# ScalarE fetches the rows of 60 steps one by one in place of 51, with 32 offsets to a load

### Which function is being tuned?

```python
feat = relu(node_features @ W_pool + b_pool)
msg = feat[src] * w[:, None]
neigh = jax.ops.segment_max(msg, dst, num_segments=N)
...
h = relu(rst / norm)
msg2 = h[src] * w[:, None]
neigh2 = jax.ops.segment_sum(msg2, dst, num_segments=N) / deg
out = relu(h @ W2_self + neigh2 @ W2_neigh + b2)
```

### What was edited?

From step 600 of the first phase on, and in the whole second phase, ScalarE issues 2.75 rows before a multiply in place of 2.25. The number of steps it fetches goes from 51 (25 and 26) to 60; these nine leave GpSimd's list of gathers. A load of offsets takes 32 registers in place of 16. SyncE's rows stay at 36 to a block.

```diff
 RL = 16
+RLA = 32
 NGS = 2
-RATE = 2.25
 STEPS = (SEQ, range(TS))
+RATE = [[2.25 if phase == 0 and t < 600 else 2.75 for t in STEPS[phase]] for phase in range(2)]
+OWED = [[int(sum(rate[:n])) for n in range(len(rate) + 1)] for rate in RATE]
+NRA = [len([n for n, t in enumerate(STEPS[phase]) if t < TS - 3 * T and OWED[phase][n] // P < OWED[phase][n + 1] // P])
+       for phase in range(2)]
...
-    b = (STEPS[phase][int(P * (m + 1) / RATE)] + 8 + T - 1) // T
+    n = min(n for n, owed in enumerate(OWED[phase]) if owed >= P * (m + 1))
+    b = (STEPS[phase][n] + 8 + T - 1) // T
     return [t for t in range(T * b + 11, T * b + 7, -1) if phase or t not in XAT][0]
...
-ROWA = [(phase, row_step(phase, m)) for phase in range(2) for m in range((25, 26)[phase])]
-NRA = [len([1 for ph, t in ROWA if ph == phase]) for phase in range(2)]
+ROWA = [(phase, row_step(phase, m)) for phase in range(2) for m in range(NRA[phase])]
...
-                for q in [q for q in range(int(RATE * n), int(RATE * (n + 1))) if q < P * NRA[phase]]:
+                for q in range(OWED[phase][n], min(OWED[phase][n + 1], P * NRA[phase])):
...
-                    if p % RL == 0:
-                        ahead[:] = [act.alloc_register(f"arow{k}_{p + r}") for r in range(RL)]
-                        act.load(ahead, IX[k:k + 1, p:p + RL])
-                    fetch_row(GA[p:p + 1, k % NGS, :], phase, ahead[p % RL], s_arow[k % NGS])
+                    if p % RLA == 0:
+                        ahead[:] = [act.alloc_register(f"arow{k}_{p + r}") for r in range(RLA)]
+                        act.load(ahead, IX[k:k + 1, p:p + RLA])
+                    fetch_row(GA[p:p + 1, k % NGS, :], phase, ahead[p % RLA], s_arow[k % NGS])
```

### What did one profiled run look like?

How to read it: one execution, slowest core, us unless ns; L and a number is a source line. 1 busy time by engine, 2 the same in 40 slices (tenths; PEclk the granted TensorE clock), 3 DMA queues, 4 the chain that set the end, 5 groups by cost and what they waited for, 6 DMA issues and landing times.

```text
span 5480.5 us, 77790 instructions
## 1 busy us (share of the span) xinstructions
PE 3649.1 (67%) x15262; PEld 1761.1 (32%) x15531; DVE 3008.0 (55%) x6733; ACT 1430.1 (26%) x4020; POOL 2905.1 (53%) x3075
## 2 busy tenths in 40 slices
PE   1344453278787778787447867777777677777765
PEld 1333332133333333333322333333333233333324
DVE  1555554356565556665445655555555565555554
ACT  1433332222222222222343222222222222222220
POOL 6454554455555555555555554555554455555555
PEclk5655555589898888899778988888898899989876
DMA  4243222222222222223432222222222232232335
GB/s 129 89 119 109 76 84 83 83 82 82 88 81 82 87 78 84 87 82 103 114 89 86 87 82 83 87 91 90 84 88 83 83 95 84 85 98 82 94 120 163
DMA packets 295498, 503.29 MB, mean 92 GB/s; under 512 B 70564, under 2 KB 212644, under 8 KB 270180
## 3 DMA queue, kind: packets, MB, share of 16 engines
q1 hardware_dynamic: 184068, 294.22, 15.6%
q0 software_dynamic: 97888, 200.72, 14.0%
q10 hardware_dynamic: 13056, 3.37, 0.3%
HBM read 260.17 MB, written 237.86 MB: 91 GB/s over the span
## 4 chain that ended last, share of the span: by engine, by line
SPq 44%; issue 28%; PE 4%; ACTq 4%; another core or an unknown queue 2%; DVE 2%; ACT 2%; DVEq 1%; DMA 1%; POOL 0%; POOLq 0%
SPq L558 36%; SPq L556 7%; ACTq L735 3%; DVEq L977 1%; SPq L539 1%; PE pM L1200 1%; ACTq L750 1%; DVE S L980 1%; PE pC L1260 0%; PE pC L1259 0%; PE pC L1258 0%; ACT F L832 0%; ACT pT L776 0%; SPq L565 0%
## 5 line engine op out<-in xcount | busy, mean ns | idle before, releaser
L640 POOL DMA_INDIRECT G<-h_tab,SRC x1411 | 1334.5, 946 | 1194.2 <-ACT pT L776 540.9
L640 POOL DMA_INDIRECT G<-feat_tab,SRC x1364 | 1296.4, 950 | 1219.0 <-ACT pT L776 437.9
L1061 DVE TENSOR_SCALAR CP<-pH,kcode 128x1024 bf16<-128x1024 bf16 x1225 | 913.0, 745 | 161.5 <-remote 54.3
L776 ACT ACTIVATE pM<-G,EW 128x128 f32<-128x128 f32 x1440 | 531.1, 371 | 1475.8 <-issue 1362.3
L776 ACT ACTIVATE pT<-G,EW 128x128 f32<-128x128 f32 x1335 | 489.9, 370 | 1486.0 <-issue 1211.5
L980 DVE SCALAR_TENSOR_TENSOR S<-S,C,pT 128x128 f32<-128x128 f32 x782 | 272.1, 348 | 774.0 <-DMA scan<-S 437.2
L1258 PE MATMUL pC<-CP,A 128*128 128x512 bf16 x1246 | 508.1, 408 | 277.4 <-DVE CP L1061 163.5
L983 DVE SCALAR_TENSOR_TENSOR S<-S,M,pT 128x128 f32<-128x128 f32 x782 | 271.4, 347 | 662.7 <-DMA scan<-S 304.2
L1258 PE MATMUL pM<-CP,A 128*128 128x512 bf16 x1150 | 462.3, 402 | 237.3 <-DVE CP L1061 154.6
L1061 DVE TENSOR_SCALAR U<-pR,kcode 128x1024 bf16<-128x1024 bf16 x735 | 547.8, 745 | 72.0 <-remote 32.7
L1232 PE MATMUL pH<-CP 128*128 128x98 bf16 x1563 | 300.0, 359 | 412.0 <-DVE CP L999 281.0
(11 more groups left out here) (203 smaller groups left out, 4252.4 us busy)
## 6 DMA issues: line engine op xcount, KB each, us to landing
scan<-S SPq DMA_DIRECT2D x97, 1032.0 KB
scan<-S SPq DMA_DIRECT2D x97, 1024.0 KB
GP<-feat_tab SPq DMA_DIRECT2D x3328, 0.5 KB
GA<-h_tab ACTq DMA_DIRECT2D x3328, 0.5 KB
GP<-h_tab SPq DMA_DIRECT2D x3328, 0.5 KB
GA<-feat_tab ACTq DMA_DIRECT2D x3200, 0.5 KB
G<-h_tab,SRC POOLq DMA_INDIRECT x1411
G<-feat_tab,SRC POOLq DMA_INDIRECT x1364
```

The costliest lines, as they stand in the source:

```text
L640: pool.indirect_dma_start(out=dst, out_offset=None, in_=table, in_offset=bass.IndirectOffsetOnAxis(ap=idx, axis=0)).then_inc(s, 16)
L776: act.activation(scaled(t), v, ACT.Copy, scale=EW[:, t:t + 1]).then_inc(s_mul, 1)
L1061: dve.tensor_scalar(HOT[phase][:, k % NHOT, :], sources(phase).bitcast(BF16), kcode[:, j:j + 1], None, ALU.is_equal).then_inc(s_o2, 1)
```

### How long did it take before?

| what | value |
|---|---|
| time, median of 3 runs | 5477.4 us (5473.2 to 5486.17) |
| the profiled execution | 5482.24 us, span 5480.5 us |
| TensorE matmul busy | 67% |
| VectorE busy | 55% |
| GpSimd busy | 53% |
| ScalarE busy | 26% |
| single rows issued by SyncE | 6656 |
| single rows issued by ScalarE | 6528 |
| indirect DMAs for the steps, GpSimd | 2775 |

### What was expected?

It took the issuing of single rows, above all SyncE's on a server shared with ScalarE, as the bound: 1152 x 0.368 = 424 us, 60% taken as 250 us, so 5477 + 250 = 5730 us, between 5530 and 5860 us.

### What happened to the run time?

Change in run time: -2.2%.

| what | before | after |
|---|---|---|
| time, median of 8 runs each | 5479.16 us (5464.3 to 5486.17) | 5355.91 us (5340.46 to 5365.08) |
| ratio | 1 | 0.9777, 95% interval 0.9761 to 0.9793 |
| span of the profiled execution | 5480.5 us | 5350.6 us |
| single rows of ScalarE | 6528 | 7680 |
| gathers of GpSimd for the steps | 2775 | 2766 |

A forecast was written before the change was run, and what follows sets the result against it.

The forecast's parts named there:

- The step that failed: Edge phases: 1152 added rows at 0.368 us on the server SyncE and ScalarE share, 424 us; 60% taken, 250 us slower.
- SyncE bounds the kernel before: Edge phases: issuing of single rows sets the end, above all SyncE's, whose queue holds 44% of the chain that ended last.
- one shared server for rows, nearly full: Both phases: SyncE and ScalarE seem to share one row-issuing server with little slack, 13184 rows at 0.368 us each.
- two chosen stretches: SyncE's 36 rows of a block: 31.00 us with ScalarE issuing 44 (0.39 us each), 14.63 us with ScalarE waiting (0.41 us).
- GpSimd is off the path, so it plays no part: Edge phases: GpSimd holds 0% of the chain; the nine gathers removed from it are off the path.
- additional rows are a cost for SyncE: Where SyncE is on the path: 1152 more rows only slow it, 424 us if always bound, 60% counted, 250 us.
- the wider load: ScalarE's offsets: 168 of 408 register loads removed, at most about 1.6 us each, winning back up to 270 us.
- The other side named in the prediction: ScalarE sets the pace, wider loads give it time, extra rows fit its waits: near 5430 us; faster by over 0.2%: 0.12.

### Why was the prediction wrong?

The direction was wrong. The step that failed is the one that charged the additional rows to SyncE, through a nearly full server that it was thought to share with ScalarE; it was put at 250 us more, and the kernel took 123 us less.

**The main cause of the gain** is that ScalarE takes longer per multiply in its bursts. Before, it multiplied every 0.64 us in a burst with two rows before each multiply; with three rows it is 0.94 us, and three rows became the usual case. With about 1200 drains of 0.39 us put before its rows, and no additional row, the kernel before came out at a ratio of 0.9759, as much as the whole change (0.9777). What is gained with the change is the time of the long stalls: in the second phase VectorE's waits for a store (304.2 us) and ScalarE's waits for a step of SyncE's rows (169.4 us) vanished, and waits of ScalarE over 8 us between multiplies, after the first 1200 us, fell from 27 (315 us) to 5 (58 us). Such a stall also stops GpSimd, whose 16 slots are full, and a burst follows it: in the 20 us after a long stall of the kernel before ScalarE began 16.3 multiplies, where the average is 12.6. SyncE's rows left each 0.37 us during those stalls and each 0.65 us in the 20 us behind them, so ScalarE runs ahead of SyncE just then. That a slower ScalarE lets SyncE keep up is the reading that fits; that the pace itself brings the gain is what the drains show.

**Right: SyncE bounds the kernel before.** It was said that SyncE's rows set the end, by their 44% of the chain. The change brought that to 11%, and with it went the waits for SyncE in the second phase and about half of those in the first.

**Wrong: one shared server for rows, nearly full.** The prediction took SyncE and ScalarE to share one server. It read 0.368 us a row over both phases (13184 rows in 4854.1 us), near 0.39 and 0.41 us in two chosen stretches, as that server's limit. It was an average of fast and slow times. After the change 14336 rows took 4678.5 us, 0.326 us a row, which such a server could not have done. The 14.63 us that SyncE took for 36 rows while ScalarE stood still was read as the same rate with one customer; but GpSimd stood still in it too, from 4335.2 to 4352.7 us:

```profile
4334.26 0.95 POOL L640 DMA_INDIRECT G<-h_tab,SRC  x1 [1.06 <-ACT pM L776]
4352.72 0.95 POOL L640 DMA_INDIRECT G<-h_tab,SRC  x1 [17.51 <-ACT pT L776]
```

In the traces SyncE's rows follow GpSimd, at 0.42 us with three gathers begun in the last 7 us and 1.17 us with five. The prediction looked for who shares with SyncE and took ScalarE; the engine that weighs most is GpSimd. ScalarE's rows are not without weight: in the kernel before, with four gathers in the last 7 us, a row of SyncE took 0.50 us where ScalarE had begun five to nine rows in that time, 0.56 us with ten to fourteen and 0.79 us with more; with five gathers no such order shows (1.36, 1.12 and 1.16 us).

**Wrong: GpSimd is off the path, so it plays no part.** 0% of the chain said only that almost none of the chain ran through a gather. Held apart by a memset after each of them, from 1.25 to 1.44 us, the gathers let the kernel before run at a ratio of 0.9653, although GpSimd had 747 us more to do.

The Trainium skill says in "DMA: Bandwidth & Descriptors", section "Issuing engines are not separate DMA queues", that DMAs begun by scalar, sync or gpsimd run on the same 16 DMA engines and interleave. The traces agree in so far as single rows of 512 bytes, which take 0.42 us behind three gathers, take 1.17 us behind five; that the meeting place is the DMA engines, no run here shows.

**Wrong: additional rows are a cost for SyncE.** 1152 rows at 0.368 us, six tenths of them counted, gave 250 us. With the rows alone (16 offsets to a load) the ratio was 0.9723. With all rows issued and nine steps gathered as well, so that GpSimd had as many gathers as before, it was 0.9809 (0.9779 to 0.9838), against 0.9777 (0.9761 to 0.9793) for the whole change: removing the nine gathers is worth little, at most some tenths of a per cent. The prediction also charged ScalarE 0.27 us for each row; a third row before a multiply did add 0.30 us, so the size was about right, but this time was the source of the gain and not a cost.

**Wrong: the wider load.** It was priced at up to 270 us saved for ScalarE, from one pair of rows (2.41 less 0.82 us), as if a load cost the same at any width. Its median is 1.30 us with 16 registers and 2.27 us with 32, so the changed kernel's 240 loads take 544 us where the 408 before took 529 us, and nothing is saved. Alone, with the rows as before, it saves 71 us of ScalarE's time and made the kernel slower, ratio 1.0043; the changed kernel came out at 0.9777 with it and at 0.9723 without, on different occasions. That its saving of ScalarE's time is what hurts fits the main cause, but was not separated from its longer single pause. The Trainium skill, "Runtime: NRT & Kernel Launch", section "Instruction fetch mechanics", gives about 200 ns for each register of a load, by the same page one from HBM. Here the registers come from `IX`, a tile in SBUF, and 16 more cost 61 ns each; for these loads the measurement decides.

**The other side named in the prediction** was a kernel near 5430 us because ScalarE sets the pace and the wider loads give it time. The direction came true by the opposite mechanism: ScalarE was given more to do.

**What stays open.** Holding the gathers apart made the kernel before faster and SyncE's rows cheaper, so their bunching is one thing that holds it back. That the change works through the same link is not shown: the share of gathers that follow the one before within 1.3 us fell just from 0.735 to 0.718, and as many rows as before stand behind five or more gathers (1256 and 1283), only cheaper, 1.08 in place of 1.22 us. Why they are cheaper with a slower ScalarE no run shows; part of the gain may lie in flatter bursts of other work. The granted clock of TensorE also rose with the change, from 0.811 to 0.836, and what that adds was not separated; TensorE held 4% of the chain before and 2% after, and with the gathers held apart the kernel before gained more at 0.810.

### What carries over to other kernels?

When engines that feed each other through a few buffers run in bursts and stalls, time added to the one that runs ahead can be a gain, as the drains showed here: look at the longest waits, over 8 us here, and at what every engine does just after them. A mean rate that looks like the limit of a shared resource has to be split by what the other engines did in the same microseconds before it is used as one. And a share of 0% in the chain does not clear an engine: its traffic can slow the one that holds 44%.

### What did the runs show of the hardware?

- In the kernel before, SyncE issued a single-row DMA of 512 bytes each 0.42 us on average with three gathers begun in the last 7 us, 1.17 us with five and 1.55 us with six. The plain register moves between the DMAs take long at the same times: 11% of SyncE's lasted 0.6 to 0.8 us where the median is 0.029 us, and of those with five gathers in the last 7 us it was 33%, with four 7%.
- A copy of 0.24 us given to ScalarE between row DMAs (1196 times) did not change the kernel's time (ratio 1.0013): the timeline shows its queue issuing rows while the engine copies. A drain of 0.39 us in the same places changed it to a ratio of 0.9759.
- A load of offsets into registers took 1.30 us at the median for 16 registers and 2.27 us for 32.
